# Output products of three head groups as three one-pass products of rounded halves, with the combined output weights split on GpSimd

### What does this kernel compute?

```python
xn = layernorm(x)                                   # 1024 x 512
q_lat = rmsnorm(xn @ q_a_w); q = q_lat @ q_b_w      # 32 heads, 128 plain + 64 rotary
kv_lat, k_pe = split(xn @ kv_a_w)                   # 64 latent + 64 rotary
kv = rmsnorm(kv_lat) @ kv_b_w                       # 32 heads, 128 key + 128 value
scores = (q_nope . k_nope + rope(q_pe) . rope(k_pe)) * 192**-0.5
idx = sum_n iw[q, n] * relu(iq[q, n] . ik[k])       # 16 indexer heads
mask = top_k(idx, 128) & causal
s = softmax(where(mask, scores, -inf)) @ v          # 32 heads x 128
s = s.reshape(1024, 4096) @ o_w                     # the output products
g = silu(xn @ W_base.T + b_base + lora(xn, top-2 of 8 experts))
out = x + s * g
```

### What does the change do?

For groups 0 to 2, 12 of the 16 pairs, both factors of an output product are split into a rounded high half and the rest, and the product is taken as high times high, low times high and high times low, each in F32R. The weights are split on GpSimd: a copy to a ring of 6 (`Wvoh`) and a subtraction in place of `Wvo` (`Wvol`). Pairs 0 to 3 are split ahead of the queries of batch 3, pairs 4 to 11 behind them. ScalarE's copies of the attention result now write the high half, and VectorE, at the place of `"ot"` in the list, subtracts it from the product bank to give the low half; TensorE waits for that. Group 3 is left as it was.

```diff
+NWVOH = 6
+SPLIT_PAIRS = NPAIR - GH // 2
...
+        OTh, OTl = (nc.alloc_sbuf_tensor_at(f"OT{n}", [P, 2, BP * P], F32R, offset=pairw_at + k * 2 * BP * P * 4)
+                    for k, n in enumerate("hl"))
+        Wvol = nc.alloc_sbuf_tensor_at("Wvol", [P, NPAIR, HID], F32R, offset=ireg_at)
+        Wvoh = sb("Wvoh", [P, NWVOH, HID], F32R)
...
-            for b in LATE_BATCHES:
-                queries(b)
+            def split_output_weights(lo, hi):
+                for p in range(lo, hi):
+                    pool.wait_ge(s_voc, p + 1)
+                    if p >= NWVOH:
+                        pool.wait_ge(s_f, p - NWVOH + 1)
+                    G.tensor_copy(Wvoh[:, p % NWVOH, :], Wvo[:, p, :]).then_inc(s_wvoh, 1)
+                    pool.wait_ge(s_wvoh, p + 1)
+                    G.tensor_tensor(Wvol[:, p, :], Wvo[:, p, :], Wvoh[:, p % NWVOH, :].bitcast(F32),
+                                    ALU.subtract).then_inc(s_wvol, 1)
+                    pool.wait_ge(s_wvol, p + 1)
+            queries(LATE_BATCHES[0])
+            split_output_weights(0, GH // 2)
+            queries(LATE_BATCHES[1])
+            split_output_weights(GH // 2, SPLIT_PAIRS)
...
-                    dst = OT[:, g % 2].rearrange("p (h b r) -> p b h r", h=GH // 2, b=NQ)
+                    dst = (OTh if g < NGRP - 1 else OT)[:, g % 2].rearrange("p (h b r) -> p b h r", h=GH // 2, b=NQ)
...
+                elif w[0] == "ot" and w[1] < NGRP - 1:
+                    g = w[1]
+                    src = ps[:, bank, :].rearrange("p (b h r) -> p b h r", b=NQ // 2, h=GH)
+                    low, high = (o[:, g % 2].rearrange("p (h b r) -> p b h r", h=GH // 2, b=NQ) for o in (OTl, OTh))
+                    for odd in range(2):
+                        for k in range(2):
+                            pp, blocks = slice(k * KVR, (k + 1) * KVR), slice(odd, NQ, 2)
+                            dve.wait_ge(s_ot, 4 * g + 2 * odd + 2)
+                            V.tensor_tensor(low[pp, blocks], src[odd * KVR:(odd + 1) * KVR, :, k * 4:k * 4 + 4],
+                                            high[pp, blocks].bitcast(F32), ALU.subtract).then_inc(s_otl, 1)
...
-                    pe.wait_ge(s_ot, 4 * w[1] + 4)
+                    pe.wait_ge(s_otl, 4 * w[1] + 4)
...
-                    pe.wait_ge(s_voc, pair + 1)
-                    pe.wait_ge(s_ot, 4 * g + 4)
-                    mm(ps[:, FBANK, :], OT[:, g % 2, j * P:(j + 1) * P], Wvo[:, pair, :], pair == 0, pair == NPAIR - GH // 2 - 1).then_inc(s_f, 1)
+                    pe.wait_ge(s_wvol, pair + 1)
+                    pe.wait_ge(s_otl, 4 * g + 4)
+                    oh, ol = (o[:, g % 2, j * P:(j + 1) * P] for o in (OTh, OTl))
+                    wh, wl = Wvoh[:, pair % NWVOH, :], Wvol[:, pair, :]
+                    mm(ps[:, FBANK, :], oh, wh, pair == 0, False)
+                    mm(ps[:, FBANK, :], ol, wh, False, False)
+                    mm(ps[:, FBANK, :], oh, wl, False, pair == SPLIT_PAIRS - 1).then_inc(s_f, 1)
```

More of the change, by code:

```diff
@@ L155, in build @@
         treg = sb("treg", [P, HC * S])
+        ireg_at = nc.sbuf_base
         ireg = sb("ireg", [P, HC * IH * ID])
         hreg = sb("hreg", [P, 2, BH * 256])
+        pairw_at = nc.sbuf_base
         pairw = sb("pairw", [P, 2, 2, BP * P])
@@ L257, in build @@
         s_zero = sem("s_zero")
+        (s_otl, s_wvoh, s_wvol) = map(sem, "s_otl s_wvoh s_wvol".split())
         block = ctx.enter_context(nc.Block())
```

### Where does the old version spend its time?

The page is one execution under the profiler, slowest core; times in us unless marked ns, Lnnn a source line. Parts: engine busy times, 40 slices in busy tenths (PEclk is TensorE's granted clock), DMA queues, the critical chain, the costliest instruction groups (busy, mean ns, idle before and its releaser), DMA issues.

```text
span 218.4 us, 4100 instructions; the slowest of 8 cores (208.5 to 218.4 us)
## 1 busy us (share of the span) xinstructions
PE 186.2 (85%) x1461; PEld 141.8 (65%) x1461; DVE 156.0 (71%) x365; ACT 130.7 (60%) x286; POOL 49.2 (23%) x54
## 2 busy tenths in 40 slices
PE   0579199999999999898759797999899799989964
PEld 0338195698889999742115786686677677767733
DVE  1286802568999999999980654867899877767663
ACT  2116305418885668699735779889655866585610
POOL 7000000000000432998942316627000000000000
PEclk9999759999999999999995999999999999999999
DMA  6998972999920087663990000000000000000001
GB/s 129 275 310 171 316 273 60 314 383 192 392 116 0 3 291 288 187 246 66 308 379 10 0 3 0 2 3 0 0 3 2 3 0 3 2 3 0 2 3 48
DMA packets 7476, 26.11 MB, mean 120 GB/s; under 512 B 1184, under 2 KB 1824, under 8 KB 6304
## 3 DMA queue, kind: packets, MB, share of 16 engines
q1 hardware_dynamic: 7456, 25.84, 37.0%
HBM read 25.58 MB, written 0.26 MB: 118 GB/s over the span
## 4 chain that ended last, share of the span: by engine, by line
PE 55%; ACT 14%; DMA 10%; issue 8%; DVE 7%; SPq 5%; ACTq 0%
PE ps L929 48%; DMA ireg<-in_iqw 6%; PE ps L1170 6%; DMA hreg<-in_vow 4%; ACT treg L626 4%; SPq L313 3%; DVE treg L895 2%; ACT treg L468 2%; ACT Qh L468 2%; ACT pairw L468 2%; DVE Sm L870 2%; SPq L300 1%; ACT treg L582 1%; DVE wearly L903 1%; DVE On L879 1%
## 5 line engine op out<-in xcount | busy, mean ns | idle before, releaser
L468 ACT ACTIVATE treg<-ps 128x384 f16<-128x384 f32 (+4 forms) x56 | 26.1, 503 | 19.9 <-PE ps L1170 19.8
L870 DVE CUSTOM_DVE_ANT_0 Sm<-ps,xreg 128x128 f32<-128x128 f32 (+7 forms) x32 | 24.1, 754 | 17.4 <-ACT xreg L468 13.5
L895 DVE TENSOR_TENSOR treg<-ps,treg 128x384 f16<-128x384 f32 (+3 forms) x48 | 25.1, 550 | 8.5 <-ACT treg L468 8.4
L626 ACT ACTIVATE treg<-Sm,nmax 128x128 f32<-128x128 f32 (+7 forms) x32 | 24.8, 774 | 3.6 <-DVE nmax L870 3.5
L1170 PE MATMUL ps<-ident,treg 128*128 128x128 f32 x144 | 22.0, 280 | 3.4 <-ACT treg L626 3.0
L929 PE MATMUL ps<-xoT,ireg 128*128 128x128 f32 x128 | 17.6, 306 | 5.8 <-DMA ireg<-in_iqw 5.8
L929 PEld LDWEIGHTS ps<-xoT,ireg 128*128 128x128 f32 x128 | 17.2, 221 | 7.5 <-DMA ireg<-in_iqw 7.1
L929 PE MATMUL ps<-KTh,Qh 128*128 128x512 f32 (+3 forms) x48 | 21.0, 437 | 0.0
L842 DVE MAX8 top<-acc 128x8 f32<-128x1024 f32 x16 | 19.6, 1226 | 0.5
L844 DVE MATCH_REPLACE8 acc<-top,acc 128x1024 f32<-128x1024 f32 x16 | 19.3, 1208 | 0.0
L929 PE MATMUL ps<-Vhl,treg 128*128 128x64 f16 x432 | 18.0, 193 | 0.9 <-DVE On L879 0.8
(11 more groups left out here) (170 smaller groups left out, 358.1 us busy)
## 6 DMA issues: line engine op xcount, KB each, us to landing
ireg<-in_vow SPq DMA_DIRECT2D x8, 576.0 KB, 8.2
ireg<-in_iqw SPq DMA_DIRECT2D x4, 1024.0 KB, 15.3
hreg<-in_headw SPq DMA_DIRECT2D x4, 1024.0 KB, 7.0
hreg<-in_vow SPq DMA_DIRECT2D x6, 576.0 KB, 6.5
xreg<-in_x SPq DMA_DIRECT2D x4, 512.0 KB, 11.9
pairw<-in_pairw SPq DMA_DIRECT2D x4, 512.0 KB, 7.2
xreg<-in_vow SPq DMA_DIRECT2D x2, 576.0 KB, 8.0
xreg<-in_WbT SPq DMA_DIRECT2D x1, 1024.0 KB, 13.5
```

The source lines that it names most:

```text
L468: return nc.scalar.activation(out, in_, ACT.Copy)
L626: nc.scalar.activation(Pr[i % 2][:, 0:n], Sm2[i % 2][:, 0:n], ACT.Exp, bias=nmax[:, i:i + 1], scale=-1.0, accum_out=den[:, i:i + 1]).then_ ...
L870: V.tensor_tensor_reduce(Sm2[i % 2][:, 0:n], src, mrep[:, mask_at(b):mask_at(b) + n], -SCALE, 3.0e38, ALU.add, ALU.min, nmax[:, i:i + 1]). ...
L895: V.tensor_tensor(PTl[:, n % NBUF, 0:nb * P], ps[:, bank, 0:nb * P], PTh[:, n % NBUF, 0:nb * P], ALU.subtract).then_inc(s_lo, 1)
```

### How fast was the old version?

| | |
|---|---|
| median of three runs | 221.09 us (218.23 to 235.82) |
| profiled execution, its own time | 220.16 us |
| its span, slowest of 8 cores | 218.4 us (cores 208.5 to 218.4) |
| PE busy (TensorE matmul) | 186.2 us, 85% |
| PEld busy (TensorE weight load) | 141.8 us, 65% |
| DVE busy (VectorE) | 156.0 us, 71% |
| ACT busy (ScalarE) | 130.7 us, 60% |
| POOL busy (GpSimd) | 49.2 us, 23% |
| PE busy, 121 to 139 us | 15.61 of 18.00 us |
| PE busy, 139 to 152 us | 12.46 of 13.00 us |
| PE busy, 152 to 165 us | 11.91 of 13.00 us |
| PE busy, 165 to 180 us | 13.68 of 15.00 us |
| PE busy, 180 to 200 us | 18.50 of 20.00 us |
| DVE busy, 152 to 165 us | 11.96 of 13.00 us |
| POOL busy, after 152 us | 0.00 us |

### What was predicted before the run?

From 121 us on, TensorE was taken as busiest, with VectorE and ScalarE close behind, so savings and stalls each count in part. Saving -3, GpSimd +1 and VectorE +2 summed to 0: 220.0 us, between 216.0 and 225.0 us.

### What happened to the run time?

Run time went up by 2.8%.

The changed kernel takes 226.0 us (median of six runs, 225.13 to 237.76). In some runs the cores of one die show a lower clock and the time is several per cent longer; such runs left out, the changed kernel stands at 1.0278 of the kernel before, with an interval of 1.0176 to 1.038. So it is slower; that it is slower by more than 2% is likely, and the interval doesn't settle it. The kernel before enters this ratio with two times only, 218.23 and 221.09 us, but twenty later ones have nearly the same middle, with medians of 219.79 us (thirteen) and 219.28 us (seven). The forecast was 220.0 us with a range up to 225.0 us; the time lies above the range.

The account below looks back on a forecast made before the run.

Parts of the forecast that it names:

- VectorE's subtractions in its ordered list: VectorE, after ScalarE's copies: four subtractions per group at 0.43 us each delay the next mask reduction; 2 us over three groups.
- half a microsecond a time: TensorE's first output product of a group was to start about 0.5 us later, waiting for VectorE's subtractions.
- The saving: TensorE's output products: 0.72 us for 1.10 us, twelve pairs giving 4.6 us, of which two thirds, 3 us, counted.
- GpSimd's price: GpSimd's splitting at 1.95 us a pair: four pairs ahead of the last rotation were to cost 1 us.
- the last rotation late and ScalarE waiting 1 us: GpSimd's last rotation ends near 148.3 instead of 142.1, so ScalarE waits 1 us for rotated queries, reaching the path through softmax.
- the rival with a copy as dear as a subtraction: GpSimd's copy costs as much as its subtraction, ending the rotation 3 us later still; no chance of its own given.
- the other eight pairs run in GpSimd's idle time: GpSimd: the eight pairs of weights not put ahead of the last rotation were to be split while it is idle.
- -3 + 1 + 2: Whole kernel: 3 us saved on TensorE, 1 us added by GpSimd, 2 us added by VectorE, sum 0.
- slower case of 226 us: GpSimd's copy as costly as its subtraction and VectorE's stalls in full, about 226 us; slower by over 2% had chance 0.21.
- the stalls: VectorE: the slower case's second condition, its three stalls from the subtractions coming through in full.

### Why was the prediction wrong?

The change lengthened the stretch from VectorE's first mask reduction of the attention to its last (tiles 0 to 31) from 83.35 to 88.65 us, and this growth of 5.3 us is nearly the whole loss. All stretches below are of cores whose clock didn't fall in them.

**The main cause, which the prediction named and undersized: VectorE's subtractions in its ordered list.** The prediction counted 2 us for all three groups, with VectorE's next mask reduction "1 us or more" later each time. The length of a subtraction was right (0.43 us forecast, four took 1.78 us). What it missed is how much stands behind them: the mask reduction, which before ran beside ScalarE's four copies of the attention result, now starts only after the last copy and the subtractions, 2.61 us after the first copy where it had been 0.64 us. So it came 2.0 us later, and the exponential behind it waited 1.77 us for VectorE. With the subtractions left out, the stretch fell from 88.65 to 84.88 us and the kernel's time to 0.9977 of before: 3.8 us where 2 were counted. When TensorE's output products no longer waited for the subtractions and these stayed, the stretch stayed too, at 88.66 us. It is thus VectorE's order of work that costs, and not the product's wait, for which the prediction had also charged half a microsecond a time.

**The saving: the term that missed by most.** The prediction took a float32 product at its recorded 1.10 us and three one-pass products at their spacing, 0.72 us. That compares a recorded duration, which overlaps the next matmul's, with a distance from start to start. By distances the product takes 0.86 us and the three take 0.78 us (0.31, 0.23 and 0.24). The saving is 0.08 us, or 1 us for twelve, where 4.6 us were counted and 3 us credited. The one-pass products alone, with no other part of the change, shortened the stretch by 0.8 us (82.56 us); full products put back within the change lengthened it by 0.8 us (89.44 us). The FP8 and Floating Point Precision page of the Trainium skill, section TensorE Precision Notes, says that true FP32 makes 4 passes through the array. The trace agrees: 0.86 us over four is 0.215 us a pass, beside 0.23 to 0.24 us from one one-pass product to the next; so three passes for four could save a quarter at most.

**GpSimd's price: the first part right, a second part missed.** The prediction had the last rotation late and ScalarE waiting 1 us. It waited 1.41 us, and the mask reduction of tile 10 came 1.06 us later (30.03 against 28.97 us). GpSimd's copy took 0.61 us and its subtraction 1.28 us, close to the 0.52 and 1.29 us assumed, so the rival with a copy as dear as a subtraction did not happen. But "the other eight pairs run in GpSimd's idle time" was wrong: part of their cost fell on VectorE. With GpSimd's splitting in place and VectorE's subtractions left out, the stretch took 84.88 us; with neither, 82.56 us, 2.3 us less. Half of that is the rotation. A further part is the two engines in each other's way: in the run without VectorE's subtractions, one multiplication of the gate on VectorE took 1.38 us in place of 0.29, beside a GpSimd subtraction of 1.28 us. With all splitting moved behind the queries, two took 1.40 and 1.43 us, and the move gained nothing in the end (88.84 us); with the multiplications replaced by copies, the four operations took 2.1 us less and the stretch fell by 2.0 us to 86.83 us. The SBUF — State Buffer page of the Trainium skill, section Summary: rules for kernel authors, says that if VectorE "has two SBUF inputs while the GpSimd op reads SBUF", the second one to issue stands still until the first has finished. The rows agree: the multiplication that began 0.03 us behind a subtraction ended 0.15 us behind it. Within the changed kernel itself this is small on most cores: the four multiplications took 0.29, 0.59, 0.65 and 0.35 us, 0.7 us more than before; on one core of eight the first took 1.41 us.

**The sum, as the runs have it.** Saving -0.8, GpSimd +2.3, VectorE's subtractions +3.8: 5.3 us. The three are steps of one chain of runs (one-pass products alone, then GpSimd's splitting, then the subtractions), so they add up by themselves and prove nothing by doing so; taken in another order GpSimd and VectorE would share the cost otherwise, since the collision of 1.38 us is in the second step and, on the core measured, gone in the third. No run has the subtractions without the splitting. The prediction's -3 + 1 + 2 had every sign right and every size too kind: the saving four times too large, the two costs half of what they are. Its own slower case of 226 us was met by luck: of its two conditions, a copy as dear as a subtraction didn't happen and only the stalls came in full, while of the saving counted at 3 us only 0.8 was there.

**The rest of the difference.** 1.0278 of about 220 us is 6 us, with an interval from 3.9 to 8.4 us, so beside the 5.3 us of the stretch no further cause is needed, and one of a microsecond or so isn't ruled out. TensorE's clock differs from core to core. In the profiled run the sixteen last pieces of group 3 took 6.73 us at a granted clock of 0.52, close to the lower level of 1.2 GHz, on the slowest core, and 3.72 us at 1.00, the level of 2.4 GHz, on the slowest core before. But four cores of eight had these products lengthened before as well (5.3 to 5.4 us), against five after (5.1 to 6.7 us). Within the stretch one core lost 0.4 us before, and four cores lost 1.3 to 2.6 us after. That these falls come from the new waits is likely from the order of events, and wasn't shown by a run.

### What carries over to other kernels?

Price a matmul by the distance to the next start, not by its recorded duration: here three one-pass products took 0.78 us and the float32 product 0.86, so there was 0.08 us a product to pay the splitting with. In a loop of four engines that each keep an ordered list, a new operation is paid for by what stands behind it in its own list: ask which exponential or transpose waits for the next item, before asking who reads the result. An operation that waits for another engine also takes away the overlap of what stands behind it with that engine's work. Work on an idle GpSimd isn't free when VectorE has operations with two SBUF inputs at the same time.

### What did the runs show of the hardware that was not expected?

- VectorE's 128x128 multiplication of two SBUF inputs grew from 0.29 us to 1.40 us beside a GpSimd subtraction. The later it started within the subtraction, the less it grew: in the changed kernel those of 0.59, 0.65 and 0.35 us started 0.82, 0.78 and 1.08 us behind one, and each ended 0.14 to 0.15 us after it. Meanwhile VectorE's subtractions for the transposed weights of the softmax, with one input in PSUM, kept their mean (551 ns after, 550 ns before, on the two pages). It happens the other way round too: in the changed kernel the first multiplication and a GpSimd subtraction started within 0.05 us of each other on all eight cores; on seven the multiplication kept its 0.29 us and the subtraction took 1.40 to 1.45 us instead of 1.28, and on core 2 the subtraction kept 1.27 us and the multiplication took 1.41.
- A copy with one float32 SBUF input, 128x128, on VectorE took 0.23 us twice, 0.29 us once and 0.63 us once; the long one ended 0.08 us after the GpSimd subtraction that it had started behind.
- TensorE's granted clock fell to half for about three microseconds (0.50 from 190 to 193 us on core 0 of the changed kernel) after stretches in which TensorE had waited. Core 0 of the changed kernel (us, then busy us of PE, PEld, DVE, ACT and POOL, granted clock), which lost 1.3 us by it:

```profile
185.00:190.00 5.00, 3.23 (x23) 2.53 (x21) 3.97 (x7) 3.28 (x9) 0.00 (x0) 0.98 0.00 0
190.00:195.00 5.00, 4.91 (x47) 4.31 (x45) 2.81 (x11) 2.70 (x6) 0.00 (x0) 0.68 0.01 3
195.00:200.00 5.00, 4.75 (x54) 4.12 (x55) 4.39 (x13) 3.02 (x7) 0.00 (x0) 1.00 0.00 2
```

  TensorE was busy for 3.23 of 5 us, waiting for VectorE's subtractions, before the clock fell. Other cores with the same waits at the same places kept 1.00, so whether a wait is followed by a fall differs from core to core. Last pieces of group 3, sixteen of 128x256, at either level, on the slowest core after and before:

```profile
213.55 6.73 PE L963 MATMUL ps<-ireg,pairw 128*128 128x256 f32 x16 [0.98 <-DVE pairw L947]
```

```profile
211.57 3.72 PE L929 MATMUL ps<-ireg,pairw 128*128 128x256 f32 x16 [0.98 <-DVE pairw L913]
```
